# Partial sums stored and loaded as 112 partitions in place of 97, in a two-layer graph network

**Trace summary.** One profiled execution on the slowest core, in us unless ns is written; L12 is line 12 of the kernel. 1 busy time (PEld: TensorE's weight loads), 2 busy tenths in 40 slices (PEclk: granted clock), 3 DMA queues, 4 the chain that ended last, 5 costly groups with the idle time before them and its releaser, 6 DMA issues.

```text
span 2527.2 us, 65157 instructions
## 1 busy us (share of the span) xinstructions
PE 1765.5 (70%) x16490; PEld 1158.3 (46%) x16491; DVE 1589.7 (63%) x7261; ACT 1887.4 (75%) x3221; POOL 1610.6 (64%) x1598
## 2 busy tenths in 40 slices
PE   1467767676766776676777766776667776577899
PEld 0244445444544544444444544444444444454565
DVE  6677777767776677777776777766767676211100
ACT  3499899998988898989898899888988889100000
POOL 2777777777777777777777777777777777000000
PEclk8577676766676677767666677766766676567899
DMA  5322222222222222222222222222222223334374
GB/s 148 92 65 58 65 64 65 60 62 60 62 60 60 57 65 56 64 57 64 57 64 56 57 64 65 56 65 56 64 56 58 56 64 55 82 98 156 122 284 177
DMA packets 296943, 195.47 MB, mean 77 GB/s; under 512 B 178254, under 2 KB 243190, under 8 KB 296410
## 3 DMA queue, kind: packets, MB, share of 16 engines
q1 hardware_dynamic: 238164, 135.87, 18.8%
q0 software_dynamic: 50512, 52.28, 11.1%
q10 hardware_dynamic: 8000, 5.00, 0.7%
HBM read 144.97 MB, written 48.81 MB: 77 GB/s over the span
## 4 chain that ended last, share of the span: by engine, by line
POOL 44%; issue 19%; PE 17%; DMA 7%; ACT 4%; DVE 4%; SPq 3%; DVEq 1%; POOLq 1%; ACTq 0%
POOL rows L580 44%; PE ps L1447 7%; PE ps L1319 5%; ACT arena_win L704 3%; DMA arena_cols<-a_dram 2%; PE ps L1369 2%; DMA arena_coef<-a_dram 2%; PE ps L1336 2%; SPq L492 2%; DMA rows<-table,idx 2%; DVE arena_win L1045 1%; DVE arena_win L1031 1%; PE ps L1457 1%; DMA acc<-a_dram 1%; SPq L387 1%
## 5 line engine op out<-in xcount | busy, mean ns | idle before, releaser
L580 POOL DMA_INDIRECT rows<-table,idx x1568 | 1592.5, 1016 | 483.5 <-issue 476.1
L701 ACT ACTIVATE edge_rows_f<-ps 128x392 fp8e4<-128x392 f32 x784 | 1476.2, 1883 | 246.3 <-PE ps L1319 245.4
L1319 PE MATMUL ps<-arena_win 128*128 128x392 bf16 x2352 | 752.3, 447 | 242.1 <-ACT arena_win L704 157.2
L1031 DVE TENSOR_SCALAR arena_win<-iota_l,keys 128x128 bf16<-128x128 f16 x2352 | 466.2, 270 | 351.8 <-PE ps L1319 346.8
L1045 DVE TENSOR_SCALAR arena_win<-iota_q,key_rel 128x392 bf16<-128x392 f16 x2352 | 672.7, 329 | 0.0
L704 ACT ACTIVATE arena_win<-ps,neg_exact 128x392 bf16<-128x392 f32 x784 | 645.7, 824 | 0.0
L1336 PE MATMUL ps<-wts,rows 128*64 128x48 f32 x6272 | 362.5, 276 | 290.2 <-DMA rows<-table,idx 249.5
L1336 PEld LDWEIGHTS ps<-wts,rows 128*64 128x64 f32 x6272 | 311.7, 187 | 493.0 <-issue 407.5
L1319 PEld LDWEIGHTS ps<-arena_win 128*128 128x128 bf16 x2352 | 209.2, 116 | 459.5 <-ACT arena_win L704 273.2
L1369 PEld LDWEIGHTS ps<-edge_rows_f,arena_rows 128*97 128x97 bf16 x4802 | 344.6, 163 | 30.8 <-issue 13.5
L1369 PE MATMUL ps<-edge_rows_f,arena_rows 128*97 128x64 fp8e4 x4802 | 339.5, 238 | 0.0
(11 more groups left out here) (175 smaller groups left out, 1245.3 us busy)
## 6 DMA issues: line engine op xcount, KB each, us to landing
a_dram<-edge_rows_f SPq DMA_DIRECT2D x101, 392.0 KB
types<-types_dram SPq DMA_DIRECT2D x204, 128.0 KB
rows<-table,idx POOLq DMA_INDIRECT x1568
keys<-keys_dram SPq DMA_DIRECT2D x784, 3.0 KB
arena_cols<-a_dram SPq DMA_DIRECT2D x4, 3136.0 KB, 10.4
acc<-a_dram SPq DMA_DIRECT2D x4, 3136.0 KB, 11.5
arena_coef<-a_dram SPq DMA_DIRECT2D x4, 3136.0 KB, 10.3
arena_coef<-a_dram SPq DMA_DIRECT2D x1, 2496.0 KB, 26.2
```

Of the source, the lines that this page charges most:

```text
L580: pool.indirect_dma_start(rows[:, u, t, :], None, tables[k], bass.IndirectOffsetOnAxis(ap=idx[:, u, t:t + 1].bitcast(u32), axis=0),).then_ ...
L701: act.activation(a_half[:, s // HW, :, (s % HW) * WD:(s % HW + 1) * WD].rearrange("p b d -> p d b"), win.rearrange("p (d b) -> p d b", b=N ...
L1031: dve.tensor_scalar(row_hot[:, j, v, :], iota_l[:, :], keys[:, 2 * u + j, v, 1:2], None, ALU.is_equal)
L1319: ins = pe.matmul(ps[:, 3 + j, 0:WCOL], row_hot[:, j, v, :], col_hot[:, j, v, :], start=v == 0, stop=v == WVIS - 1)
```

**Timings so far.**

| what | value |
|---|---|
| median of 3 runs | 2517.1 us (2513.47 to 2528.23) |
| span of the profiled execution | 2527.2 us |
| GpSimd, gathers L580 | 1568 issues, 1592.5 us busy |
| TensorE busy, share | 1765.5 us, 70% |
| granted TensorE clock, 1160 to 2140 us (main loop) | 0.68 |
| granted TensorE clock, 2140 to 2240 us | 0.61 |
| granted TensorE clock, 2240 to 2330 us | 0.73 |
| granted TensorE clock, 2330 to 2440 us | 0.94 |

**Reference program.**

```python
# layer 0: relational convolution, 32 edge types, 4 bases
h = relu(layernorm(x))
msg = einsum('ebo,eb->eo', einsum('ei,bio->ebo', h[src], weight), w_comp[etype]) * edge_weight[:, None]
x = x + relu(segment_sum(msg, dst, 6250) + bias)
# layer 1: two mean-aggregating convolutions, 64 -> 32 -> 64
h = relu(layernorm(x))
def conv(x, W_l, b_l, W_r):
    mean = segment_sum(x[src], dst) / maximum(counts, 1)[:, None]
    return mean @ W_l + b_l + x @ W_r
x = x + conv(relu(conv(h, W1_l, b1, W1_r)), W2_l, b2, W2_r)
```

**Modification.** The rows of `early_dram` become 112 in place of 97, and the three DMA calls that store or load them take 112 partitions. The matmuls and the copy on ScalarE still touch 97 rows.

```diff
     H3W = 3 * HID + 1
+    HROW = 112
-    early_dram = nc.dram_tensor("early_dram", (HALVES + 4, H3W, HDST), f32).ap()
+    early_dram = nc.dram_tensor("early_dram", (HALVES + 4, HROW, HDST), f32).ap()
...
-                sp.dma_start(early_dram[HALVES + 2 + h, :, :], early_st[0:H3W, h, :]).then_inc(early_stored[h], 16)
+                sp.dma_start(early_dram[HALVES + 2 + h, :, :], early_st[0:HROW, h, :]).then_inc(early_stored[h], 16)
...
                 sp.dma_start(early_dram[bass.ds(index, 1), :, :].rearrange("a p n -> p (a n)"),
-                             early_st[0:H3W, h, :]).then_inc(early_stored[h], 16)
+                             early_st[0:HROW, h, :]).then_inc(early_stored[h], 16)
...
-                        sp.dma_start(early_ld[0:H3W, e % NBUF, :].rearrange("p (h d) -> p h d", d=HDST),
+                        sp.dma_start(early_ld[0:HROW, e % NBUF, :].rearrange("p (h d) -> p h d", d=HDST),
                                      early_dram[c * CH + 2:(c + 1) * CH + 2, :, :].rearrange("h p d -> p h d")
                                      ).then_inc(early_loaded[e % NBUF], 16)
```

**Predicted.** The prediction took the dense stage, about 2163 to 2388 us, to be bound by its load queue. It summed 2517 - 60 (waits for chunks) - 18 (clock) = 2439 us, with a range of 2418 to 2460 us.

**Effect.** New time over old: 0.9594, so faster.

The kernel after takes 2420.9 us (median of 4 runs, 2415.2 to 2422.8), the kernel before 2517.7 us (4 runs, 2513.5 to 2528.2). The ratio is 0.9594, with a 95% interval of 0.9566 to 0.9621: 4% faster. By the medians that is 96.8 us. Of 13 runs of the kernel before that stand beside two of the experiments, one took 6074.3 us, in a slow state, and is left out of their ratios.

A forecast was written before the change was run, and what follows sets the result against it.

The forecast's parts named there:

- Main cause: Dense stage load queue: each 97-row partial-sum load runs on one DMA engine at 16 GB/s, 12.4 us, delaying the next chunk.
- How the rows are dealt out: Partial-sum load: 112 rows go as 7 to each of 16 engines, 97 cannot; the load takes about 0.9 us.
- The waits for chunks: TensorE in the dense stage: nearly all of 60.1 us in eleven waits for matrix chunks comes back.
- One reading behind this step: Dense stage load queue: the following 704 KB chunk lands 17.7 us after issue, its issue held up for 16.11 us.
- The clock: TensorE in the dense stage: the granted clock rises earlier, another 20 us less a few for VectorE waits, counted as 18.
- the two terms: Dense stage gains summed side by side: 60 us from chunk waits and 18 us from an earlier clock rise.
- The stores: Main loop: the 101 small stores also spread out, but GpSimd's 1568 gather issues set that loop, so given nothing.
- The forecast's way to a slower end: Dense stage: 112-partition load stays on one engine, 1.9 us more in eleven rounds, about 2538 us; slower chance 0.02.

**Why the prediction was right in its cause and wrong in one step.**

**Main cause: right.** The kernel is 4% faster, 2517.7 to 2420.9 us, because the load of the partial sums is spread over all DMA engines in place of one. With 97 rows the load moved at 15 to 16 GB/s, which is over 12 us for 198,656 B, and the next matrix chunk stood behind it in the same queue. With 112 rows it runs at 220 to 295 GB/s. Putting the load alone back to 97 partitions gave 2518.5 us, 0.9977 of the time of before; giving the load alone 112 partitions, with stores and DRAM layout as before, took 0.9629 of the time of before. The first pass of the dense stage went from 230.2 to 137.9 us, the second stayed at 139.2 us.

**How the rows are dealt out: right.** The forecast held that 112 = 7 x 16 rows go to 16 engines and 97, a prime, to one. With 113 rows, prime again, the rate was 15 to 16 GB/s and the kernel 1.0% slower than before; with 106 = 2 x 53 rows it was 31 to 32 GB/s, and the kernel took 0.973 of the time of before. The Trainium skill, page "DMA: Bandwidth & Descriptors", section "Why a DMA increments its semaphore by 16 and not by 1", says that a transfer uses the largest number of engines up to 16 that divides the slowest dimension of both sides. These four counts agree: 15 to 16, 15 to 16, 31 to 32 and 220 to 295 GB/s for 97, 113, 106 and 112 rows. How many engines worked is read from these rates, which stand at one to two to about sixteen; no view here names the engine of a packet.

**The waits for chunks: right.** The forecast gave back nearly all of TensorE's 60.1 us in eleven waits. The view after names none of them. TensorE's idle time in the stage fell by 54.6 us, as some came back elsewhere: the first dense matmuls' waits grew from 6.4 to 8.9 us, and the transposes' for VectorE from 1.5 to 3.0 us. One reading behind this step joined two chunks: the chunk of 704 KB that landed 17.7 us after its issue was itself issued in 12.9 us, and the 16.1 us told beside it are the issue of a chunk of 1984 KB. The sum doesn't use either.

**The clock: the step that failed.** The forecast counted 20 us for a clock that rises earlier, less a few for waits on VectorE, so 18 us beside the 60 us of waits, and came to 2439 us with a range of 2418 to 2460. TensorE's busy time in the first pass fell by 37.8 us, 161.9 to 124.1, twice that term. Its granted clock there was 0.72 before and 0.93 after. In the kernel after it was 0.50, the lower of its two levels (1.2 GHz), up to about 2163 us, and 1.00 (2.4 GHz) from there to the end of the pass. A better way to the figure was at hand in the trace before: busy time times mean clock is 116.5 us, so at the full clock the 161.9 us would have become about 116.5, and the term could have been anything up to 45 us. This is an estimate; the product came to 115.4 us after, and to 111 to 118 us in the runs with other loads. The forecast took a share of it for no reason that a row gave.

The term has no one size either. With the load alone at 112 partitions, and no wait for chunks left, the clock rose only at about 2188 us in the profiled execution, and busy time fell by 28.6 us, to 133.3; why it rose later isn't shown. Both sizes are above the 18 us. So the total gain was larger than the 78 us forecast: 96.8 us by the medians, with 2420.9 us at the low edge of the range, and 102 us by the ratio, whose 2415.5 us (0.9594 x 2517.7) lies just under it. Of the 96.8 us the first pass holds 92.3; the other 4 to 5 us no run explains.

**What the two terms have to do with each other.** The forecast had the clock rise because the gaps go, which is so, and priced waits and clock side by side. As a split of the first pass they do add up: 54.6 us less idle and 37.8 us less busy time are its 92.3 us. But they belong to one change of limit, and the clock's part can't be had without the other. With matmuls added to fill a part of TensorE's waits, the kernel before kept its slow load, the clock rose from 0.72 to 0.89, TensorE still waited 33.4 us for chunks, and the time stayed at 0.9990 (0.9968 to 1.0013) of before: while the queue sets the pace, a faster TensorE only waits longer. Once the load is short, TensorE sets the pace, busy for 124.1 of 137.9 us, and then its clock counts. So the stage's new time is TensorE's work at the clock it gets with no long waits, plus the waits that remain, 124.1 + 13.8 = 137.9 us. The Trainium skill, page "TensorE: Matmul & The Clock Gate", section "HAM oscillation — how this bites in real kernels", describes a kernel whose waits for the next tile send TensorE back to its lower clock at each tile. The trace agrees, with 0.72 beside waits of up to 7.1 us and 0.93 without them; that the lost clock by itself cost the kernel before no time is what the added matmuls show.

**The stores: the forecast gave them nothing, and little is there.** With stores and DRAM block at 112 and the load at 97, the ratio is 0.9977, and its interval leaves them 0 to 0.45%. The first dense load came 13.9 us earlier in the profiled execution after the change than in that before, but with the main loop and stores of before it came as early as 2141.2 us in another run, so that difference isn't shown to be theirs.

**The forecast's way to a slower end** was that 112 rows aren't dealt out either and the load stays on one engine with 15% more bytes, for 2538 us. It didn't happen with 112, but with 113 rows the kernel did what that line described: 15 to 16 GB/s, 24.3 us more in the first pass than before, and 2550.6 us against 2523.8 us for the kernel before beside it.

**What to carry to other kernels.**

Look at the rate of each load where it runs alone: 16 GB/s beside 400 GB/s for its neighbours gives away a transfer that runs on one engine, and padding its row count from a prime to a multiple of 16 paid for the 15% more bytes here many times over. When one limit gives way, don't guess the waits and the slow clock that it caused as two gains of their own; work out what the next limit takes under its own new conditions, here TensorE's busy time at the clock that it reaches without the waits (124.1 us at 0.93 in place of 161.9 us at 0.72). And a small wait doesn't show that a queue is off the path: with 106 rows TensorE waited 13.5 us for chunks, yet the queue's issues stood back to back and the first pass was 28.7 us longer than with 112.

**What the runs showed of the hardware.**

One short transfer on one engine blocked the whole queue. While 198,656 B trickled out at 16 GB/s, the issue of the following chunk lasted 12.9 to 19.6 us instead of 0.37 us, and the busy share of the 16 engines was 0.09 (2182 to 2190 us), although a chunk by itself kept it at 0.95 (2262 to 2264 us).

TensorE's clock is a result as much as a cause. Added matmuls that nobody reads lifted it from 0.72 to 0.89 in the first pass and shortened the chunk matmuls from 113.8 to 98.7 us, while the kernel's time stayed at 0.9990 (0.9968 to 1.0013) of before, because the load queue set the pace.
